# Edge counts of a graph network built by 32 targets at a time, a third of the lane one-hots on GpSimd

### What does this kernel compute?

```python
src = jax.random.randint(jax.random.fold_in(_gk, 2), (50000,), 0, 3125, jnp.int32)
dst = jnp.minimum((3125 * jax.random.uniform(jax.random.fold_in(_gk, 3), (50000,)) ** 2.0).astype(jnp.int32), 99999)
_o = jnp.argsort(dst, stable=True)
src, dst = src[_o], dst[_o]
...
edge_index = jnp.stack([src, dst])
x = _layernorm(x + _L0_gnn_ref(x, edge_index, ...), axis=-1)
x = _layernorm(x + _L1_gnn_ref(x, edge_index, edge_attr_32, ...), axis=-1)
x = _layernorm(x + _L2_gnn_ref(x, src, dst, ...), axis=-1)
x = _layernorm(x + _L3_gnn_ref(x, src, dst, ...), axis=-1)
```

### What does the change do?

A window now has 32 targets (`WD`), so a key one-hot has 800 columns and there are 100 windows, four to a block, with four PSUM places of 1024 columns. The smallest number of turns of a window stays two. The lists that hold a key and a lane for each tile grow from 768 to 1023 entries. The lane one-hot of every third tile is made by GpSimd, for the first 192 turns unrolled and then in a loop that copies the lane column first. The 25 gathers of `row_dst` are issued one for every eight of these turns, and ScalarE waits for each block's own. TensorE reads the windows' bounds into registers 20 at a time, three of the reads (and a short one) between windows.

```diff
@@ -47,7 +47,8 @@
 HID = 512
 HC = HID // P
 AE = 33
-WD = 64
+WD = 32
+QS = P // WD
 NW = NP // WD
 KEYS = NB * WD
 LAYERS = 3
@@ -62,9 +63,11 @@
 U_SCALE = float(np.sqrt(np.float32(1.0 / N)))
 CB = 512
 NCB = -(-NP // CB)
-LT = 768
+LT = 1023
 LC = 512
+KR = NP // 2
 TW = 3
+EACH = 8
 TC = 4
 EC = 9
 ET = 3
@@ -80,6 +83,7 @@
 MM3 = 4 * NB + 2 * NCB
 EARLY = 2 * GB
 CALLS = 5
+RL = 20
 
 T = -(-E // P)
 EP = P * T
...
@@ -602,7 +607,8 @@
 
             pool.sem_inc(s_tile, TW)
             pool.sem_inc(s_count, 1)
-            pool.sem_inc(s_part1, 2)
+            pool.sem_inc(s_part1, QS)
+            pool.sem_inc(s_lane_oh, 1)
             pool.sem_inc(s_store0, 16)
             pool.sem_inc(s_store1, 16)
             pool.sem_inc(s_ef_mm, 3 * ET)
...
@@ -654,11 +660,37 @@
                            allow_small_or_imprecise_dtypes=True)
             nc.gpsimd.memset(carry_t[:, 0, 0:1], -MARK)
             nc.gpsimd.memset(carry_t[:, 1, 0:1], MARK).then_inc(s_const, 1)
+            def last_lane(i, tile, at):
+                pool.wait_ge(s_tile, TW * i + TW)
+                if tile is lanes_now:
+                    pool.sem_inc(s_past, 1)
+                nc.gpsimd.tensor_scalar(onehot_lane[:, TW - 1, :], lane_row[:], tile[:, at:at + 1], None,
+                                        ALU.is_equal).then_inc(s_lane_oh, 1)
+
+            def later_lane(i):
+                at = (TW * i + (TW - 1)).with_bounds(min_val=0, max_val=LT - 1)
+                pool.wait_ge(s_lane_oh, i + 1)
+                pool.sem_inc(s_past, 1)
+                nc.gpsimd.tensor_copy(lanes_now[:], lane_at[:, ds(at, 1)]).then_inc(s_lanes_now, 1)
+                pool.wait_ge(s_lanes_now, i - (EACH * (NB - 1) - 1))
+                pool.sem_inc(s_past, 1)
+                last_lane(i, lanes_now, 0)
+
             pool.wait_ge(s_row_idx, 1)
+            pool.wait_ge(s_ranges, 1)
+            turns = pool.value_load(ranges[0:1, NW:NW + 1], min_val=2 * NW, max_val=LT // TW)
+            pool.wait_ge(s_tables, 2)
             for b in range(NB):
+                if b:
+                    pool.wait_ge(s_row_dst, 16 * b)
                 nc.gpsimd.indirect_dma_start(
                     row_dst[:, b, :], None, ins["in_dst_pt"],
                     bass.IndirectOffsetOnAxis(ap=row_idx[:, b:b + 1], axis=0)).then_inc(s_row_dst, 16)
+                if b + 1 < NB:
+                    for i in range(EACH * b, EACH * b + EACH):
+                        last_lane(i, lane_at, TW * i + TW - 1)
+            with pool.Fori(EACH * (NB - 1), turns) as i:
+                later_lane(i)
 
             pool.wait_ge(s_most, 1)
             nc.gpsimd.partition_all_reduce(most[:, 1:2], most[:, 0:1], P, RMAX).then_inc(s_flag, 1)
...
@@ -792,8 +824,9 @@
                 for j in range(TW):
                     at = (TW * i + j).with_bounds(min_val=0, max_val=LT - 1)
                     dve.wait_ge(s_tile, TW * i + (j + 1))
-                    V.tensor_scalar(onehot_lane[:, j, :], lane_row[:], lane_at[:, ds(at, 1)], None, ALU.is_equal)
-                    V.tensor_scalar(onehot_key[:, j, :], key_row[:], key_at[:, ds(at, 1)], None,
+                    if j < TW - 1:
+                        V.tensor_scalar(onehot_lane[:, j, :], lane_row[:], lane_at[:, ds(at, 1)], None, ALU.is_equal)
+                    V.tensor_scalar(onehot_key[:, j, :], key_row[:, 0:KEYS], key_at[:, ds(at, 1)], None,
                                     ALU.is_equal).then_inc(s_oh, 1)
 
             dve.wait_ge(s_count, NB + 1)
@@ -1370,28 +1403,29 @@
             act.wait_ge(s_keys, 4)
             A.copy(key_at[:, LC:LT], bank(5)[:, 0:LT - LC])
             A.copy(lane_at[:, LC:LT], bank(7)[:, 0:LT - LC]).then_inc(s_tables, 1)
-            act.wait_ge(s_row_dst, 16 * NB)
             act.wait_ge(s_const, 6)
 
             def half(tile, h):
-                return tile[:].rearrange("p (k h d) -> p k h d", h=2, d=WD)[:, :, h, :]
+                return tile[:].rearrange("p (k h d) -> p k h d", h=QS, d=WD)[:, :, h, :]
 
             with act.Fori(0, NB) as b:
-                for h in range(2):
-                    now = psum[:, 2048 * h:2048 * h + KEYS].rearrange("p (k d) -> p k d", d=WD)
+                for h in range(QS):
+                    now = psum[:, 1024 * h:1024 * h + KEYS].rearrange("p (k d) -> p k d", d=WD)
                     act.wait_ge(s_prime, 1)
-                    act.wait_ge(s_win, 2 * b + (h + 1))
+                    act.wait_ge(s_win, QS * b + (h + 1))
                     if h == 0:
                         act.wait_ge(s_store0, 16 * b + 16)
                     act.wait_ge(s_prime, 1)
                     A.activation(half(part_now[0], h), now, ACT.Copy,
-                                 accum_out=sums[:, ds(2 * b + h, 1)]).then_inc(s_part0, 1)
-                    act.wait_ge(s_minus, 2 * b + (h + 1))
+                                 accum_out=sums[:, ds(QS * b + h, 1)]).then_inc(s_part0, 1)
+                    act.wait_ge(s_minus, QS * b + (h + 1))
                     if h == 0:
                         act.wait_ge(s_store1, 16 * b + 16)
                     act.wait_ge(s_prime, 1)
                     A.copy(half(part_now[1], h), now).then_inc(s_part1, 1)
                     if h == 0:
+                        act.wait_ge(s_prime, 1)
+                        act.wait_ge(s_row_dst, 16 * b + 16)
                         act.wait_ge(s_prime, 1)
                         act.wait_ge(s_count, b + 1)
                         rows = row_dst[:, ds(b, 1), :].rearrange("p a t -> p (a t)")
@@ -1399,9 +1433,9 @@
                             last = A.activation(below[:, k, :], rows, ACT.Relu, bias=node[:, k, ds(b, 1)], scale=-1.0,
                                                 accum_out=above[:, k, ds(b, 1)])
                         last.then_inc(s_count, 1)
-                act.wait_ge(s_part0, 2 * b + 2)
+                act.wait_ge(s_part0, QS * b + QS)
                 act.dma_start(at_part[0][ds(b, 1)].rearrange("a p n -> (a p) n"), part_now[0][:]).then_inc(s_store0, 16)
-                act.wait_ge(s_part1, 2 * b + 4)
+                act.wait_ge(s_part1, QS * b + 2 * QS)
                 act.dma_start(at_part[1][ds(b, 1)].rearrange("a p n -> (a p) n"), part_now[1][:]).then_inc(s_store1, 16)
 
             def split(n, source, at, groups=None, between=None):
@@ -1721,11 +1755,19 @@
                 mm = T_.matmul(bank(0)[:, b:b + 1], row_below[:, b * P:(b + 1) * P], one16[:], start=True, stop=True)
             mm.then_inc(s_row_count, 1)
             tables(1, LC, LT)
-            regs = [pe.alloc_register(f"start_{w}") for w in range(NW + 1)]
+            regs = {}
+
+            def read_starts(lo):
+                now = range(lo, min(NW + 1, lo + RL))
+                for w in now:
+                    if w >= 2 * RL:
+                        nc.free_register(regs[w - 2 * RL])
+                    regs[w] = pe.alloc_register(f"start_{w}")
+                pe.load([regs[w] for w in now], ranges[0:1, now.start:now.stop])
+
             pe.wait_ge(s_ranges, 1)
-            for lo in range(0, NW + 1, 26):
-                part = slice(lo, min(NW + 1, lo + 26))
-                pe.load(regs[part], ranges[0:1, part])
+            read_starts(0)
+            read_starts(RL)
             pe.wait_ge(s_tables, 2)
             pe.wait_ge(s_row_idx, 1)
 
@@ -1734,33 +1776,37 @@
             def tiles(m, h, start):
                 for j in range(TW):
                     pe.wait_ge(s_prime, 1)
+                    if j == TW - 1:
+                        pe.wait_ge(s_lane_oh, m + 2)
+                        pe.wait_ge(s_prime, 1)
                     pe.wait_ge(s_oh, TW * m + (j + 1))
                     for lo, hi in chunks:
-                        mm = T_.matmul(psum[:, 2048 * h + lo:2048 * h + hi], onehot_lane[:, j, :], onehot_key[:, j, lo:hi],
+                        mm = T_.matmul(psum[:, 1024 * h + lo:1024 * h + hi], onehot_lane[:, j, :], onehot_key[:, j, lo:hi],
                                        start=(start and j == 0), stop=False, skip_group_check=True)
                     mm.then_inc(s_tile, 1)
 
             def without_first_part(b, h):
                 pe.wait_ge(s_prime, 1)
-                pe.wait_ge(s_part0, 2 * b + h)
-                rows = part_now[0][:].rearrange("p (k h d) -> p k h d", h=2, d=WD)[:, :, 1 - h, :]
+                pe.wait_ge(s_part0, QS * b + h)
+                last = (h - 1) % QS
+                rows = part_now[0][:].rearrange("p (k h d) -> p k h d", h=QS, d=WD)[:, :, last, :]
                 for lo, hi in chunks:
-                    mm = T_.matmul(psum[:, 2048 * (1 - h) + lo:2048 * (1 - h) + hi], minus_one[:],
+                    mm = T_.matmul(psum[:, 1024 * last + lo:1024 * last + hi], minus_one[:],
                                    rows[:, lo // WD:hi // WD, :], start=False, stop=True, skip_group_check=True)
                 mm.then_inc(s_minus, 1)
 
             def window(b, h, lo, hi, first):
```

(25 more changed lines are left out.)

### What did one profiled run look like?

One profiled execution on the slowest core, in us unless ns is written; L12 is line 12 of the kernel. 1 busy time (PEld: TensorE's weight loads), 2 busy tenths in 40 slices (PEclk: granted clock), 3 DMA queues, 4 the chain that ended last, 5 costly groups with the idle time before them and its releaser, 6 DMA issues.

```text
span 3102.8 us, 46873 instructions
## 1 busy us (share of the span) xinstructions
PE 2313.8 (75%) x11918; PEld 1333.6 (43%) x11965; DVE 1957.0 (63%) x6054; ACT 768.4 (25%) x1597; POOL 1287.2 (41%) x1342
## 2 busy tenths in 40 slices
PE   6999869999896999765666777666667666666582
PEld 3444435675464656433333444333334433333351
DVE  8999766647535345655555786555557865555576
ACT  0245652252113112200000152111112621111122
POOL 4000000000300000777777627777775277777741
PEclk9999989999898999877777888777778887777796
DMA  4123338726652554655555316555553165555521
GB/s 136 64 106 127 128 147 253 240 72 234 216 179 88 185 174 165 210 195 196 202 196 196 117 62 210 202 199 188 196 202 99 65 224 203 195 196 202 189 81 42
DMA packets 151745, 510.51 MB, mean 165 GB/s; under 512 B 32178, under 2 KB 51664, under 8 KB 150720
## 3 DMA queue, kind: packets, MB, share of 16 engines
q1 hardware_dynamic: 94254, 348.26, 31.8%
q0 software_dynamic: 43536, 93.43, 10.7%
q10 hardware_dynamic: 13826, 67.12, 5.4%
HBM read 278.56 MB, written 230.13 MB: 164 GB/s over the span
## 4 chain that ended last, share of the span: by engine, by line
PE 32%; POOL 25%; DVE 14%; issue 12%; DMA 11%; ACT 4%; DVEq 1%; ACTq 0%
POOL rows_g L688 25%; PE psum L1805 13%; DMA rows_g<-a_dram,src_pt 9%; PE psum L1739 8%; DVE run L867 2%; PE psum L2059 2%; DVE run L1211 2%; DMA at_part<-part_now 2%; PE psum L1837 1%; DVE run L1208 1%; PE psum L1748 1%; PE psum L2036 1%; PE psum L1895 1%; DVE hs L1251 1%; PE psum L1904 1%
## 5 line engine op out<-in xcount | busy, mean ns | idle before, releaser
L688 POOL DMA_INDIRECT rows_g<-a_dram,src_pt x1173 | 1131.1, 964 | 812.4 <-DMA a_dram<-g 455.9
L1805 PE MATMUL psum<-hs,slab 128*128 128x384 bf16 x6600 | 1175.9, 339 | 52.7 <-DVE hs L849 46.4
L1805 PEld LDWEIGHTS psum<-hs,slab 128*128 128x128 bf16 x6600 | 673.5, 102 | 573.0 <-issue 185.5
L1208 DVE SCALAR_TENSOR_TENSOR run<-run,mask_pt,rows_g 128x128 f32<-128x128 f32 x1170 | 405.1, 346 | 595.1 <-DMA rows_g<-a_dram,src_pt 588.6
L1211 DVE SCALAR_TENSOR_TENSOR run<-run,mask_pt,rows_g 128x128 f32<-128x128 f32 x1170 | 402.4, 344 | 0.1
L1996 PE MATMUL psum<-identity,std_now 128*128 128x128 f32 x75 | 33.8, 450 | 459.6 <-ACT std_now L1625 459.6
L1739 PE MATMUL psum<-onehot_key,onehot_lane 128*128 128x512 bf16 (+1 forms) x1921 | 345.7, 334 | 12.2 <-issue 8.5
L796 DVE TENSOR_SCALAR onehot_key<-key_row,key_at 128x1600 bf16<-128x1600 f16 x492 | 309.5, 629 | 0.0
L1622 ACT ACT_TABLE_LOAD x48 | 61.6, 1283 | 714.2 <-DVE var_tmp L1172 714.2
L1739 PEld LDWEIGHTS psum<-onehot_key,onehot_lane 128*128 128x128 bf16 x1968 | 157.0, 98 | 185.8 <-DVE onehot_key L796 21.2
L1996 PEld LDWEIGHTS psum<-identity,std_now 128*128 128x128 f32 x75 | 13.3, 177 | 485.6 <-ACT std_now L1625 485.2
(11 more groups left out here) (336 smaller groups left out, 2678.9 us busy)
## 6 DMA issues: line engine op xcount, KB each, us to landing
slab<-at_part SPq DMA_DIRECT2D x200, 800.0 KB, 4.9
scan_dram<-run SPq DMA_DIRECT2D x291, 512.0 KB, 2.8
at_part<-part_now ACTq DMA_DIRECT2D x50, 800.0 KB, 4.0
sums_dram<-run ACTq DMA_DIRECT2D x43, 576.0 KB, 5.3
rows_g<-a_dram,src_pt POOLq DMA_INDIRECT x1173, 2.5
rows_g<-in_attr SPq DMA_DIRECT2D x43, 148.5 KB
a_dram<-g SPq DMA_DIRECT2D x15, 320.0 KB, 2.6
agg<-sel_dram SPq DMA_DIRECT2D x3, 1600.0 KB, 8.3
```

What stands on the lines that cost most here:

```text
L688: nc.gpsimd.indirect_dma_start(rows_g[:, k % RING, j, :], None, a_dram, bass.IndirectOffsetOnAxis(ap=src_pt[:, t:t + 1], axis=0)).then_inc ...
L1208: V.scalar_tensor_tensor(at[:, 0:D], before[:, 0:D], mark, rows, ALU.add, ALU.max).then_inc(s_run, 1)
L1805: T_.matmul(ps[:, 0:3 * D], counts[:, k * P:(k + 1) * P], hs[:, k, at:at + 3, :].rearrange("p s f -> p (s f)"), start=(k == 0), stop=False ...
```

### How fast was the old version?

| what | value |
|---|---|
| time, median of 3 | 3109.63 us (3104.18 to 3110.64) |
| the profiled execution: its time, its span | 3104.66 us, 3102.8 us |
| count build, first tile to last second copy | about 34 to 441 us |
| edge tiles multiplied (key one-hots) | 492 in 50 windows: 164 turns |
| busy in the span: TensorE, VectorE, ScalarE, GpSimd | 75%, 63%, 25%, 41% |
| VectorE busy, 80 to 200 us, and 320 to 440 us | 116.46 and 87.73 of 120 us |
| TensorE busy, 80 to 200 us, and 320 to 440 us | 118.48 and 98.33 of 120 us |
| granted TensorE clock, 40 to 440 us | 0.99 to 1.00 |
| stores of counts: issue to landing | 50 of 800 KB, median 4.0 us |
| fourth block's first store, the last block's | issued at 166.01 us and 440.1 us |

### What was predicted before the run?

VectorE bounds early blocks, the copy-subtract-copy chain with store landing the late ones. The early gain (132 to 92 us) cancels against 40 us lost late; lists 3, reloads about 8, closer stores a few: plus 12, 3121 us, range 3090 to 3150.

### Faster or slower?

Change in run time: +1.6%.

| | before | after |
|---|---|---|
| time, median | 3106.9 us (3104.16 to 3110.64) | 3157.49 us (3153.32 to 3157.76) |
| ratio to before, 95% interval | | 1.0159 (1.0141 to 1.0176) |
| span of the profiled execution | 3102.8 us | 3155.5 us |
| first tile's product | 33.10 us | 30.07 us |
| first store of the fourth block, of the last block | 166.01, 440.1 us | 141.25, 490.0 us |

The changed kernel is about 51 us slower. Nearly all of that lies in the count build, which ends 50 us later; from there to the end the kernels are 2.8 us apart (2662.7 and 2665.5 us). Within the build the first four blocks end 25 us earlier and the other 21 lose 75 us.

A forecast was written before the change was run, and what follows sets the result against it.

The forecast's parts named there:

- Late blocks wait for a chain, and the store is in it: Count build from the middle on: copy, subtraction, second copy and once per block the store's landing set the pace; store wait 3.75 us.
- The length of a late block: Each of the other 21 blocks pays the chain four times: 14.8 us, say 15, against 13.1 before; costs 40 us.
- A first copy to its second: ScalarE's copy pair in a late block: 2.62 us before, 1.53 at half the columns, since accumulator read and signals stay.
- GpSimd's lanes and gathers fit inside such a turn: Late blocks of the count build: GpSimd's lane one-hots and gathers fit inside a turn; no time added for them.
- A turn of VectorE falls from 2.1 us to 1.3: Count build: an 800-column key one-hot takes 0.34 us, so a turn costs VectorE 1.3 us instead of 2.1.
- The half-size key row: VectorE's key one-hot of 800 columns in the count build should take 0.34 us.
- The first four blocks: Start of the count build: these blocks fall from about 132 us to about 92.
- Turns: Count build: the two-turn minimum for 32 targets gives 231 turns instead of 164, all windows past the fifteenth at two.
- Registers and longer lists: Three register reloads of 20 between windows cost about 8 us; longer lists ahead of the build cost 3 us.
- The other side: Four PSUM places loosen the chain, late blocks take 13 us, total about 3080 us; chance of faster 0.29.

### Why the prediction had the direction and missed the size

The changed kernel took 3157.5 us against 3106.9, 51 us more. The forecast was 12 us more, with a range that ended at 3150.

**The main cause, shown.** Two costs grew when the windows were halved, and together they are more than the halved one-hots gave. One is the landing of a block's stores, for which ScalarE waits before it may overwrite its copy buffers `part_now`: it costs 58 us with windows of 32 and 22 with windows of 64. The other is GpSimd's part, its lane one-hots and the gathers between them: 30 us against 6. Both were taken away one by one and together; with a second pair of copy buffers a block's copies wait only for the stores of two blocks before.

| kernel | windows of 64 | windows of 32 |
|---|---|---|
| lanes on VectorE, one pair of copy buffers | 3106.1 us (before) | 3127.2 us |
| every third lane on GpSimd, one pair | 3112.1 us | 3157.5 us (after) |
| lanes on VectorE, two pairs | 3084.5 us | 3069.9 us |
| every third lane on GpSimd, two pairs | not run | 3099.4 us |

Along one path through the table: the landing of the stores costs 3157.5 - 3099.4 = 58.1 us with windows of 32 (3127.2 - 3069.9 = 57.3 with the lanes on VectorE) and 3106.1 - 3084.5 = 21.6 with windows of 64, so the change lays 36.5 us of it bare. GpSimd's part costs 3099.4 - 3069.9 = 29.5 us. Halving the windows itself gives 3084.5 - 3069.9 = 14.6 us. 36.5 + 29.5 - 14.6 = 51.4 us, the whole loss.

**Late blocks wait for a chain, and the store is in it.** Right. Late blocks are here the 21 after the fourth; the chain is ScalarE's copy of a window out of PSUM, TensorE's subtraction of it, the second copy, and once in a block the landing of the stores. The forecast gave 3.75 us from a block's last copy to the next block's first; measured were 3.60 (176.91 to 180.51 us). ScalarE's waits for stores rose from 29.6 us in 11 blocks to 69.8 us in 23 of 25, because a first window of two short turns is through 0.9 us after the start of the block's last copy (1.82 us in a late block before) and covers next to nothing of the landing.

**The length of a late block.** The forecast was 14.8 us, rounded to 15, as a sum over ScalarE's copies. With all lanes on VectorE four blocks in a row had first stores 15.1 to 15.4 us apart (149.64, 164.74, 180.18, 195.28, 210.38 us), so the chain was sized within 3% of their mean, 15.2; the mean of all 21 was 15.6. In the changed kernel the plain blocks took 15.9 us and the mean was 16.6. A first copy to its second was put at 1.53 us; behind a store it took 1.94 (180.51 to 182.45), since the second store, issued at 177.76, landed only 4.6 us later. At the end of the block it took 2.31 (190.46 to 192.77), where TensorE was late for the subtraction behind a gather and a lane of GpSimd. These two terms make up what this block of 15.86 us has above the sum.

**"GpSimd's lanes and gathers fit inside such a turn."** A turn is three edge tiles. This is the step that failed, and it holds most of the missing 39 us. It put GpSimd at nothing; with all lanes and gathers put back as before, the kernel took 3127.2 us instead of 3157.5, so they cost 30 us. A lane one-hot took GpSimd 0.62 to 1.14 us, and nothing in the trace before had a row for it. It is in a loop: it may start when TensorE has read the third tile of a turn, and TensorE needs it for the third tile of the next. In the first window one-hots of 1.01 and 0.73 us followed each other with 0.74 us between them, in which TensorE's product and two signals lie; that makes the 1.6 us of a turn, while VectorE's rows by themselves need about 1.3. With 24 of the 25 gathers left out, the build ended 12.4 us earlier. With all lanes and gathers put back it ended 29 us earlier, so the other 17 us are left for the one-hots and their signals.

**A turn of VectorE falls from 2.1 us to 1.3.** The half-size key row was sized right (0.33 us from its start to the next row: 37.20 to 37.53 us). But where GpSimd makes the third lane, the turn takes 1.6 us, more than the 1.5 us of three lanes on VectorE. The first four blocks fell from 132 us to 111 and not to 92; with all lanes on VectorE they came to 103. So the forecast had not only put GpSimd's lanes at nothing but had counted what they take off VectorE as a gain: over the 65 turns of these blocks, 1.5 us instead of about 1.3 makes the 11 us between 92 and 103.

What GpSimd's one-hots do to VectorE's rows is small: the key one-hot took 440 ns in the mean with GpSimd's lanes and 423 without, the longest 796 and 512. With one gather instead of 25 the longest was 547, so the longest ones go with the gathers. GpSimd's own one-hot varied from 0.62 us to 1.14. The Trainium skill, SBUF — State Buffer, section "SBUF: two separate sides", describes the port pair that these two engines share as an exclusive lock, held for a whole instruction, when VectorE runs in a two-port mode or has two inputs in SBUF. The key row's higher mean would fit that, but its median stayed the same (423 and 422 ns), so most of VectorE's rows were not held; which mode they ran in no row shows. No run here took the sharing alone away, so its share of the 17 us is open.

**Turns.** 231 were forecast from the draw of the targets, 232 were made.

**Registers and longer lists.** 8 and 3 us were forecast. With all lanes on VectorE the three blocks that hold a reload took 16.7 us against 15.1 for their neighbours, some 5 us together. In the changed kernel the same three took 19.9, 18.6 and 17.2 us against 15.9; of the first, 2.2 us are a longer wait for a store (4.93 us against 2.77). The longer lists ahead put the first key one-hot 1.4 us later (25.80 against 24.37), and the first product came earlier all the same (30.07 against 33.10): TensorE stood idle for 2.2 us before it instead of 8.0, with 40 registers loaded ahead of it instead of 51. With the lanes on VectorE the two terms came to 5 - 3 us where 11 were forecast, and these 9 us hid a part of the miss. The missing 39 us are then, roughly, 30 for GpSimd's part, 11 in the first four blocks, 8 in late blocks that took 15.4 us without the reloads and not 15, less these 9.

**The other side.** The forecast gave 0.29 to a faster kernel, mainly by way of four PSUM places that loosen the chain, so that a late block takes 13 us. Late blocks of 13.1 us were reached only with lanes on VectorE and a second pair of copy buffers (3069.9 us). With the same four PSUM places and one pair of copy buffers they took 15.6: the copy buffers held the chain.

### What carries over to other kernels?

When tiles are made smaller, list what comes once per tile or per group and does not shrink with it (a store's landing, a copy-subtract-copy round, a minimum of turns), and see how much of it the old tile's length hid. Here the answer to the store was a second pair of copy buffers, worth 22 us with the large windows and 58 with the small ones. Before a share of a loop goes to another engine, find the row of that very operation on that engine and the latency loop it enters: here an idle engine that needs 0.85 us for what takes the busy one 0.26, and another 0.74 us for a product and the two signals, set the pace once the turn would have been shorter than their sum, 1.6 us. GpSimd's part cost 6 us with the large windows and five times that with the small ones, so both halves of a combined change want their own measurement.

### What did the runs show of the hardware that was not expected?

- GpSimd took 0.62 to 1.14 us for an is-equal one-hot of 128x128 (f16 to bf16) in the changed kernel, VectorE 0.23 to 0.47 us for the same.
- VectorE's rows of 1600 and 800 columns took 630 and 423 ns, and the starts of key and next lane lay 0.55 and 0.33 us apart: half the columns saved 0.22 us.
- Stores of 800 KB that are issued 0.72 us apart took 4.4 to 4.6 us to land in the median of a kernel, against 3.9 to 4.0 us where they were issued 1.39 us apart.
